# Softmax attention in a four-layer transformer kernel: projected values of four batches in one PSUM bank

## The chip, the cores and the metric

The kernel runs on one core of a Trainium2 chip. The metric is the device time of one launch in microseconds (us). The engines of the core are named PE (TensorE, matmuls; PEld is its weight loading), DVE (VectorE), ACT (ScalarE), POOL (GpSimd) and SP (SyncE, which here issues all DMAs).

## The reference, cut to what matters

The program is four layers, each an attention over a context followed by a feed-forward part, with a residual sum after each; 64 batches of 64 rows of 256 numbers, all in float32 from the host. The change lies in the attention of the third layer:

```
def _L2_xattn_ref(query, key_value, Wq, bq, Wk, bk, Wv, bv, Wo, bo):
    Q = query @ Wq.T + bq
    K = key_value @ Wk.T + bk
    V = key_value @ Wv.T + bv
    Q = Q.reshape(B, S, NUM_HEADS, HEAD_DIM).transpose(0, 2, 1, 3)
    K = K.reshape(B, T, NUM_HEADS, HEAD_DIM).transpose(0, 2, 1, 3)
    V = V.reshape(B, T, NUM_HEADS, HEAD_DIM).transpose(0, 2, 1, 3)
    scale = 1.0 / np.sqrt(HEAD_DIM).astype(np.float32)
    scores = jnp.einsum('bhsd,bhtd->bhst', Q, K) * scale
    attn = jax.nn.softmax(scores, axis=-1)
    ctx = jnp.einsum('bhst,bhtd->bhsd', attn, V)
    ctx = ctx.transpose(0, 2, 1, 3).reshape(B, S, D_MODEL)
    return ctx @ Wo.T + bo
...
    x = x + _L2_xattn_ref(_layernorm(x, axis=-1), ctx_2048, L2_xattn_Wq, L2_xattn_bq, L2_xattn_Wk, L2_xattn_bk, L2_xattn_Wv, L2_xattn_bv, L2_xattn_Wo, L2_xattn_bo)
```

Here there are 16 heads of 16 numbers, 64 query rows and 64 context rows in each batch.

## The kernel before

The stages of the four layers run one after the other, each in a block of its own that ends with a barrier of all engines. X, the residual stream, stays in SBUF as 32 tiles of 128 rows (two batches a tile). `softmax_attention` works in 8 groups g of 4 tiles, so 8 batches a group. Each engine's program is written out by hand and runs in steps: `rounds` calls `step(g, w)` for g from 0 to 8. Step g makes the front of group g (normalised rows turned, queries, keys and values projected) and the back of group g - 1 (scores, softmax, weighted sums, output projection), interleaved in six slots i = 0 to 5. Semaphores join the engines.

In one step PE does, slot by slot (bg is g - 1; tiles of bg are numbered 0 to 3):

- slot 0: `z_turned(g)`, the transposes of the normalised rows into both banks of psG; it waits until all values of the group before have been taken out of psG (`v_taken`);
- slot 1: scores of tile 1, turn of tile 0's weights, projection of the queries, weighted values of tile 0;
- slot 2: scores of tile 2, `turn_out` of tile 0 (transposes of the attention output into psF), turn of tile 1, projection of the keys, weighted values of tile 1, `project_out` of tile 0 (output projection, also in psF);
- slot 3: scores 3, `turn_out` 1, turn 2, then the values of group g that `V_AT[3]` lists, weighted values 2, `project_out` 1;
- slot 4: `turn_out` 2, turn 3, the values that `V_AT[4]` lists, weighted values 3, `project_out` 2;
- slot 5: scores of tile 0 of group g, `turn_out` 3, the values that `V_AT[5]` lists, `project_out` 3.

psG is two PSUM banks. `values_of(g, b)` on PE projects the values of one batch b: four matmuls (two chunks of the depth, and the even and the odd heads on the two halves of the partitions), which fill 128 columns of bank b % 2. Each float32 matmul stands as two records in the trace, so a batch is 8 records. From b = 2 on it waits until the batch that used this bank two before has been taken. `values_of` on DVE (line 2406) takes each batch with two instructions, one for each half of the partitions, which add the bias and write into VB, the tile that the weighted values read one step later.

DVE's slot order is: largest score and shift of a tile (`max_and_shift`, lines 2415 and 2420), then in slot 5 before, in slots 3 and 4 ahead of what follows, the values; then the reciprocal and the scaled output AO (lines 2438, 2442), the residual sum out of psF (`all_X`, line 2447), and in slot 3 the normalisation of the next group's rows (line 697). psF is one bank, so `turn_out` of a tile waits for the residual sum of the tile before it (`x_done`).

ACT copies psG and psF into SBUF (ZT, QT, KT, AT), copies the turned weights (line 1035) and takes the exponent (line 2549). SP loads the context of a group (CG, line 2369) as soon as the values of the group before are projected (`v_used`), and expands the keys (KX, 32 DMAs in two halves, line 996) as soon as they are in KT.

Of the kernel before, what the change touches and what calls it, by code (L numbers as in the profile page):

```python
# [8 lines left out]
ALU = mybir.AluOpType  # L9
# [5 lines left out]
P = 128  # L15
B, L, D = 64, 64, 256
N = B * L
T = N // P
G = 4
NG = T // G  # L20
KC = D // P
# [3 lines left out]
NH, DH = 16, 16  # L25
# [43 lines left out]
def held(engine, value):  # L69

    return value if isinstance(value, int) else engine.snap(value)

def spread(ap, dim, n):

    return ap.unsqueeze(dim).to_broadcast(list(ap.shape[:dim]) + [n] + list(ap.shape[dim:]))
# [571 lines left out]
def is_group(g):  # L647

    return not isinstance(g, int) or 0 <= g < NG
# [262 lines left out]
BG = 2 * G  # L912
# [1417 lines left out]
def softmax_attention(nc, io, X, CT, ident, KX, VB):  # L2330


    V_AT = [[], [], [], [0, 1, 2], [3, 4, 5], [6, 7]]
    with ExitStack() as ctx:
        s = Scope(nc, ctx, "satt")
        WQ, WK, WV, WO = (s.sb(x, [P, KC, D]) for x in ("WQ", "WK", "WV", "WO"))
        bq, bk = s.sb("bq", [P, KC]), s.sb("bk", [P, KC])
        bv, bo = s.sb("bv", [P, D]), s.sb("bo", [P, D])
# [5 lines left out]
        heads = Heads(nc, s, ident, KX, VB)  # L2344
# [3 lines left out]
        CG = s.sb("CG", [P, KC, G * P])  # L2348
# [4 lines left out]
        psG = s.ps("psG", [P, 2, 512])  # L2353
# [6 lines left out]
        with nc.Block() as block:  # L2360

            @block.sync
            def _(sp):
                def front(g, w):
                    at, vs, ks = (held(sp, v) for v in (g * (G * P), g * BG, g * 6 + 6))
                    free = heads.free_after(sp, g)

                    sp.wait_ge(v_used, vs)
                    sp.dma_start(CG[:], CT[:, :, bass.ds(at, G * P)]).then_inc(c_in, 16)
                    sp.wait_ge(taken, ks)  # L2370
                    heads.expand(sp, g, lambda rows, c, half: KT[rows, c, half * HG:(half + 1) * HG], free)

                rounds(sp, lambda g, w: front(g, w) if is_group(g) else None, NG)
# [19 lines left out]
            @block.vector  # L2393
            def _(dve):
                v = nc.vector

                def values_of(g, w, b):

                    dve.wait_ge(v_used, g * BG + b + 1)
                    if b == 0 and later(g, 2):  # L2400

                        dve.wait_ge(heads.valued, g * G - G)
                    for hp in range(2):
                        rows = slice(hp * L, (hp + 1) * L)
                        take = lambda x: x.rearrange("p (i h d) -> p i h d", h=2, d=DH)[:, :, hp, :]
                        v.tensor_tensor(heads.VB[rows, w, b, :, hp, 0:DH],
                                        psG[rows, b % 2, 0:D // 2].rearrange("p (i d) -> p i d", d=DH),
                                        take(bv[rows, :]), ALU.add).then_inc(v_taken, 1)

                def max_and_shift(g, i):  # L2410
                    t = g * G + i
                    p = i % 2
                    S = heads.psS[:].rearrange("p c (h t) -> p (c h) t", t=L)
                    dve.wait_ge(heads.scored, t + 1)
                    v.tensor_reduce(mx[:, p], S, AX.X, ALU.max).then_inc(maxed, 1)  # L2415

                    if later(g, 1) or i > 1:
                        dve.wait_ge(heads.turned, 2 * t - 2)
                    dve.wait_ge(maxed, t + 1)
                    v.tensor_tensor(heads.PB[:, p], S, spread(mx[:, p], 2, L), ALU.subtract).then_inc(  # L2420
                        heads.s_taken, 1)

                def step(g, w):
                    bg = g - 1
                    for i in range(G + 2):
                        if is_group(bg) and 1 <= i < G:
                            max_and_shift(bg, i)
                        if is_group(g) and i == G + 1:

                            max_and_shift(g, 0)  # L2430
                        if is_group(g):
                            for b in V_AT[i]:
                                values_of(g, w, b)
                        if is_group(bg) and 1 <= i <= G:
                            t = bg * G + i - 1
                            p = (i - 1) % 2
                            dve.wait_ge(heads.valued, t + 1)
                            v.reciprocal(rs[:, p], heads.out()[:, :, DH]).then_inc(inverted, 1)
                            dve.wait_ge(inverted, t + 1)
                            if later(bg, 1) or i > 2:  # L2440
                                dve.wait_ge(ao_turned, t - 1)
                            v.tensor_tensor(AO[:, p], heads.out()[:, :, 0:DH], spread(rs[:, p], 2, DH),
                                            ALU.mult).then_inc(heads.o_taken, 1)
                        if is_group(bg) and i >= 2:
                            t = bg * G + i - 2
                            dve.wait_ge(projected, t + 1)
                            v.tensor_tensor(X[:, t, :], psF[:, 0:D], X[:, t, :], ALU.add).then_inc(x_done, 1)  # L2447

                        if is_group(g + 1) and i == 1:
                            norm.take_stats(dve, g + 1)  # L2450
                        if is_group(g + 1) and i == 3:
                            dve.wait_ge(used, g * 6 + 2)
                            norm.normalise(dve, g + 1, Z)

                norm.on_vector(dve, 0, Z)
                rounds(dve, step, NG)

            @block.tensor
            def _(pe):

                def z_turned(g):
                    pe.wait_ge(norm.normed, g * G + G)
                    for k in range(KC):

                        pe.wait_ge(v_taken, g * 2 * BG)
                        for j in range(G):
                            mm = nc.tensor.transpose(psG[:, k, j * P:(j + 1) * P], Z[:, j, k * P:(k + 1) * P], ident[:])
                        mm.then_inc(used, 1)
# [9 lines left out]

                def values_of(g, b):

                    if b < 2:
                        pe.wait_ge(taken, g * 6 + 5 + b)
                    else:
                        pe.wait_ge(v_taken, g * 2 * BG + 2 * (b - 1))
                    for k in range(KC):
                        for hp in range(2):
                            own_heads = WV[:, k, :].rearrange("p (i h d) -> p i h d", h=2, d=DH)[:, :, hp, :]
                            mm = nc.tensor.matmul(psG[hp * L:(hp + 1) * L, b % 2, 0:D // 2],
                                                  CG[:, k, b * L:(b + 1) * L], own_heads, start=(k == 0),
                                                  stop=(k == KC - 1), skip_group_check=True)  # L2490
                    mm.then_inc(v_used, 1)

                def turn_out(g, j):
# [17 lines left out]
                def step(g, w):  # L2511
                    bg, bw = g - 1, 1 - w
                    if is_group(bg):
                        pe.wait_ge(v_taken, (bg + 1) * 2 * BG)
                    for i in range(G + 2):
                        if is_group(bg) and 1 <= i < G:
                            heads.scores(pe, bg, bw, i)
                        if is_group(g) and i == G + 1:

                            pe.wait_ge(taken, g * 6 + 4)  # L2520
                            heads.scores(pe, g, w, 0)
                        if is_group(bg) and i >= 2:
                            turn_out(bg, i - 2)
                        if is_group(bg) and 1 <= i <= G:
                            heads.turn(pe, bg, i - 1)
                        if is_group(g):
                            if i == 0:
                                z_turned(g)
                            if i == 1:
                                project(g, 0, WQ, ZT)  # L2530
                            if i == 2:
                                pe.wait_ge(c_in, g * 16 + 16)
                                project(g, 1, WK, CG)
                            for b in V_AT[i]:
                                values_of(g, b)
                        if is_group(bg) and 1 <= i <= G:
                            heads.values(pe, bg, bw, i - 1)
                        if is_group(bg) and i >= 2:
                            project_out(bg, i - 2)
# [973 lines left out]
```

## Time and profile before

| | us |
|---|---|
| three runs | 2091.5, 2098.03, 2098.66 (median 2098.03) |
| the profiled execution, own time | 2095.7 |
| its span, first to last instruction | 2093.8 |
| PE busy over the span | 1423.5 (68%) |
| DVE busy | 1382.9 (66%) |
| ACT busy | 1120.2 (54%) |
| first transposes of the softmax attention stage (line 2467) | start 1366.46 |
| its last residual sum (line 2447) | start 1679.64 |

The span is that of the profiled execution alone; the own time lies 1.9 us above it. Times within the trace are counted from the start of the span. An engine's busy share is a mean over stages with different limits; the stage that is changed lasts some 313 us of the 2093.8.

### The profile page before, as it was taken

What the parts mean: (1) busy time and instruction counts of PE and PEld (TensorE: products, weight loads), DVE (VectorE), ACT (ScalarE), POOL (GpSimd) and SP (SyncE); (2) the same over time, 40 slices, a digit from 0 to 9 for tenths busy, and PEclk for the clock granted to TensorE, in tenths of its full rate; (3) what the DMA queues carried; (4) which work ended last, traced back from release to release, by engine and by line L of the source; (5) the groups of instructions that cost most, each with busy time, mean ns of one, the idle gap of its engine ahead of it and who ended that gap; (6) DMA issues with size and microseconds to landing.
All of it is one profiled execution on the core that took longest, in us unless ns stands there. A gap on an engine that the chain in (4) does not pass through costs nothing. (4 is left out here: it accounts for less than half of the span.)

```text
span 2093.8 us, 33634 instructions
## 1 busy us (share of the span) xinstructions
PE 1423.5 (68%) x11186; PEld 871.1 (42%) x11186; DVE 1382.9 (66%) x2946; ACT 1120.2 (54%) x1552; POOL 498.2 (24%) x903
## 2 busy tenths in 40 slices
PE   3339999999569965988616666368998836675111
PEld 3315555555357742444411333235555522443010
DVE  6647878878244533587667999435565557874896
ACT  4517777777411213665527889523343426886454
POOL 4412233333310032111013343100101011211663
PEclk9999999999879986999855667679999958887555
DMA  5653555555310002333110000011101030000111
GB/s 168 203 123 76 127 128 128 134 127 133 69 46 0 0 5 40 67 66 67 37 64 1 0 1 0 26 31 27 36 24 37 12 106 1 1 1 9 42 50 41
DMA packets 100486, 118.01 MB, mean 56 GB/s; under 512 B 33825, under 2 KB 86249, under 8 KB 95757
## 3 DMA queue, kind: packets, MB, share of 16 engines
q1 hardware_dynamic: 100364, 116.48, 22.1%
q8 instruction: 66, 1.08, 0.2%
q14 instruction: 56, 0.45, 0.1%
HBM read 80.07 MB, written 22.88 MB: 49 GB/s over the span
## 5 line engine op out<-in xcount | busy, mean ns | idle before, releaser
L610 DVE TENSOR_REDUCE ratt_nmax<-ratt_psS 128x2 f32<-128x512 f32 x512 | 318.1, 683 | 95.7 <-PE ratt_psS L502 95.4
L576 ACT ACTIVATE ratt_E<-ratt_psT 128x1024 f32<-128x1024 f32 x256 | 255.0, 1023 | 108.7 <-PE ratt_psT L524 108.7
L502 PE MATMUL ratt_psS<-ratt_K,ratt_Q 72*128 72x256 bf16 x1024 | 204.1, 283 | 42.0 <-DMA ratt_K<-context_parts 36.8
L524 PE MATMUL ratt_psT<-ratt_Q,ratt_K 75*128 75x256 bf16 x1024 | 195.8, 275 | 4.9 <-DMA ratt_Q<-ratt_rows 4.6
L537 PE MATMUL ratt_psO<-ratt_E,ratt_V 128*32 128x256 f32 x2048 | 137.9, 387 | 0.7 <-ACT ratt_E L576 0.7
L502 PEld LDWEIGHTS ratt_psS<-ratt_K,ratt_Q 72*128 72x128 bf16 x1024 | 80.0, 99 | 138.2 <-issue 65.4
L524 PEld LDWEIGHTS ratt_psT<-ratt_Q,ratt_K 75*128 75x128 bf16 x1024 | 99.4, 98 | 22.7 <-DMA ratt_Q<-ratt_rows 5.0
L3388 PE MATMUL final_psT<-final_identh,final_Z 128*128 128x128 f16 x64 | 8.2, 310 | 110.7 <-ACT final_Z L3422 110.7
L1008 PE MATMUL gatt_psS<-heads_KX,gatt_QT 128*64 128x512 f32 x256 | 68.2, 657 | 12.2 <-DMA heads_KX<-all_CT 12.2
L2415 DVE TENSOR_REDUCE satt_mx<-satt_psS 128x16 f32<-128x1024 f32 x32 | 39.0, 1219 | 56.4 <-PE satt_psS L1008 56.4
L2190 PE MATMUL nffn_psH<-nffn_W,nffn_QT 128*128 128x512 bf16 x128 | 55.8, 585 | 29.1 <-ACT nffn_H L2269 20.3
L537 PEld LDWEIGHTS ratt_psO<-ratt_E,ratt_V 128*32 128x32 f32 x2048 | 53.6, 109 | 50.4 <-issue 27.4
L892 ACT COPY sffn_XS<-sffn_psG 128x512 f32<-128x512 f32 x8 | 4.7, 586 | 124.6 <-PE sffn_psG L841 124.6
L1008 PE MATMUL satt_psS<-heads_KX,satt_QT 128*64 128x512 f32 x256 | 65.1, 631 | 8.2 <-DMA heads_KX<-satt_KT 6.9
L1260 DVE SCALAR_TENSOR_TENSOR gatt_PB<-gatt_psS,gatt_PB 128x512 f32<-128x512 f32 x64 | 43.0, 689 | 38.4 <-PE gatt_psS L1008 36.8
L2382 POOL TENSOR_TENSOR all_X<-all_X,satt_bo 128x1024 f32<-128x1024 f32 (+1 forms) x8 | 18.9, 2360 | 202.3 <-DVE all_X L2447 202.3
L2561 ACT COPY satt_AT<-satt_psF 128x256 f32<-128x256 f32 x32 | 11.9, 373 | 99.9 <-PE satt_psF L2498 99.9
L2847 PE MATMUL gffn_psG<-gffn_WG,gffn_QT 128*128 128x512 bf16 x128 | 48.3, 467 | 23.4 <-DVE gffn_H L2744 20.9
L2744 DVE SCALAR_TENSOR_TENSOR gffn_H<-gffn_psU,gffn_uwu,gffn_S 128x512 f32<-128x512 f32 x64 | 45.8, 744 | 26.2 <-ACT gffn_S L2919 25.5
L858 PE MATMUL sffn_psH<-sffn_XS,sffn_W 128*128 128x256 f32 x256 | 59.6, 392 | 3.8 <-ACT sffn_XS L892 3.8
L867 PE MATMUL sffn_psO<-sffn_W,sffn_H 128*128 128x256 f32 x256 | 57.4, 382 | 4.4 <-ACT sffn_H L902 4.4
L2220 PE MATMUL nffn_psO<-nffn_W,nffn_HT 128*128 128x256 bf16 x256 | 47.6, 349 | 18.5 <-DVE all_X L2109 17.2
(472 smaller groups left out, 3706.9 us busy)
## 6 DMA issues: line engine op xcount, KB each, us to landing
ratt_Q<-z_parts SPq DMA_DIRECT2D x32, 576.0 KB
ratt_K<-context_parts SPq DMA_DIRECT2D x96, 192.0 KB
gatt_V<-in_ctx_dram SPq DMA_DIRECT2D x16, 512.0 KB, 6.1
z_parts<-prep_ZS SPq DMA_DIRECT2D x48, 128.0 KB, 2.6
context_parts<-prep_CS SPq DMA_DIRECT2D x48, 128.0 KB, 2.3
head_sums<-ratt_O SPq DMA_DIRECT2D x64, 72.0 KB
all_X<-in_x_dram SPq DMA_DIRECT2D x8, 512.0 KB
prep_C<-in_ctx_dram SPq DMA_DIRECT2D x8, 512.0 KB
```

Of the source, the lines that this page charges most:

```text
L502: mm = nc.tensor.matmul(psS[:, RING[h], c * D:(c + 1) * D], Q9[0:R, buf, h, k % 2, c * P:(c + 1) * P], K9[0:R, buf, h, k % 2, :], start=Tr ...
L524: mm = nc.tensor.matmul(psT[:, p % 2, e, c, :], K9[0:RM, buf, h, u, c * P:(c + 1) * P], Q9[0:RM, buf, h, u, :], start=True, stop=True)
L537: mm = nc.tensor.matmul(psO[32 * g:32 * g + 32, q, :], V9[:, b, c, q * 4 + g, :], E[:, 2 * b + q, g, c, :], start=(c == 0), stop=(c == KC ...
L576: nc.scalar.activation(E[:, 2 * b + p // 2, 2 * (p % 2):2 * (p % 2) + 2], psT[:, p % 2], ACT.Exp, scale=SCALE).then_inc(exped, 1)
L610: nc.vector.tensor_reduce(nmax[:, k % 2, h, :], psS[:, RING[h]].rearrange("p (c t) -> p c t", c=2), AX.X, ALU.max, negate=True).then_inc(m ...
L858: mm = nc.tensor.matmul(psH[:, f % 2, ff, :], W1[:, k, c * P:(c + 1) * P], XS[:, k, :], start=(k == 0), stop=(k == KC - 1))
L867: mm = nc.tensor.matmul(psO[:, b, :], H[:, c, b * P:(b + 1) * P], W2[:, c, :], start=(c == 0), stop=(c == FC - 1))
L1008: mm = self.nc.tensor.matmul(self.psS[b * L:(b + 1) * L, c, :], self.QT[:, w, c, at:at + L], self.KX[:, j // 2, c, :, key:key + L], start= ...
L2190: nc.tensor.matmul(psH[:, j % 2, cols], QT[:, g % 2, k, j * P:(j + 1) * P], W1[:, k, cols], start=(k == 0), stop=False)
L2220: mm = nc.tensor.matmul(psO[:, j % 2, 0:D], HT[:, j % 2, n, :], W2[:, n, :], start=(n == 0), stop=(n == FF // P - 1))
L2744: v.scalar_tensor_tensor(H[:, g % 2, j, h * HALF:(h + 1) * HALF], psU[:, h, :], uwu[:, g % 2, j:j + 1], S[:, h, :], ALU.mult, ALU.mult).th ...
L2847: nc.tensor.matmul(psG[:, h, :], QT[:, g % 2, k * G + j, :], WG[:, k, cols], start=(k == 0), stop=(k == KC - 1))
```

## The change

Eight batches of a group are no longer projected one at a time into alternate banks. Four of them (HB = 4) are projected into the four quarters of one bank of psG, first batches 0 to 3 into bank 0 in slot 3, then batches 4 to 7 into bank 1 in slot 4; slot 5 has none. PE waits once for each four, for ACT's copy of the keys out of that bank, and signals once (`v_used` counts 2 a group in place of 8). DVE takes each four with two instructions of 512 columns on 64 partitions, in place of eight of 128 columns (`v_taken` counts 4 a group in place of 16). The number of matmuls is the same.

```
-    V_AT = [[], [], [], [0, 1, 2], [3, 4, 5], [6, 7]]
+    V_AT = [[], [], [], [0], [1], []]
+    HB = BG // 2
...
-                    at, vs, ks = (held(sp, v) for v in (g * (G * P), g * BG, g * 6 + 6))
+                    at, vs, ks = (held(sp, v) for v in (g * (G * P), g * 2, g * 6 + 6))
...
-                    dve.wait_ge(v_used, g * BG + b + 1)
+                    dve.wait_ge(v_used, g * 2 + b + 1)
...
-                        v.tensor_tensor(heads.VB[rows, w, b, :, hp, 0:DH],
-                                        psG[rows, b % 2, 0:D // 2].rearrange("p (i d) -> p i d", d=DH),
-                                        take(bv[rows, :]), ALU.add).then_inc(v_taken, 1)
+                        v.tensor_tensor(heads.VB[rows, w, b * HB:(b + 1) * HB, :, hp, 0:DH],
+                                        psG[rows, b, :].rearrange("p (n i d) -> p n i d", n=HB, d=DH),
+                                        spread(own, 1, HB), ALU.add).then_inc(v_taken, 1)
...
-                        pe.wait_ge(v_taken, g * 2 * BG)
+                        pe.wait_ge(v_taken, g * 4)
...
-                    if b < 2:
-                        pe.wait_ge(taken, g * 6 + 5 + b)
-                    else:
-                        pe.wait_ge(v_taken, g * 2 * BG + 2 * (b - 1))
-                    for k in range(KC):
-                        for hp in range(2):
...
+                    pe.wait_ge(taken, g * 6 + 5 + b)
+                    for n in range(HB):
+                        at = (b * HB + n) * L
+                        for k in range(KC):
+                            for hp in range(2):
...
-                        pe.wait_ge(v_taken, (bg + 1) * 2 * BG)
+                        pe.wait_ge(v_taken, (bg + 1) * 4)
```

Below are PE's rows of slots 3 to 5 of step 1 and the transposes that open step 2, in the kernel before. A row gives the line, the operation, out<-in by tile names, the shape of the output and how many stand in a row; psS are scores, psP turned weights, psO weighted values, psF the output, psG the front.

```order
L1023 MATMUL satt_psP<-all_ident,satt_PB 128x128 x8
L2488 MATMUL satt_psG<-satt_WV,satt_CG 64x128 x12
L1044 MATMUL satt_psO<-heads_VB,satt_PT 64x34 x16
L2507 MATMUL satt_psF<-satt_WO,satt_AT 128x256 x2
L2498 MATMUL satt_psF<-all_ident,satt_AO 128x128 x2
L1023 MATMUL satt_psP<-all_ident,satt_PB 128x128 x8
L2488 MATMUL satt_psG<-satt_WV,satt_CG 64x128 x12
L1044 MATMUL satt_psO<-heads_VB,satt_PT 64x34 x16
L2507 MATMUL satt_psF<-satt_WO,satt_AT 128x256 x2
L1008 MATMUL satt_psS<-heads_KX,satt_QT 64x512 x4
L2498 MATMUL satt_psF<-all_ident,satt_AO 128x128 x2
L2488 MATMUL satt_psG<-satt_WV,satt_CG 64x128 x8
```

The same place in the changed kernel:

```order
L1023 MATMUL satt_psP<-all_ident,satt_PB 128x128 x8
L2488 MATMUL satt_psG<-satt_WV,satt_CG 64x128 x16
L1044 MATMUL satt_psO<-heads_VB,satt_PT 64x34 x16
L2507 MATMUL satt_psF<-satt_WO,satt_AT 128x256 x2
L2498 MATMUL satt_psF<-all_ident,satt_AO 128x128 x2
L1023 MATMUL satt_psP<-all_ident,satt_PB 128x128 x8
L2488 MATMUL satt_psG<-satt_WV,satt_CG 64x128 x16
L1044 MATMUL satt_psO<-heads_VB,satt_PT 64x34 x16
L2507 MATMUL satt_psF<-satt_WO,satt_AT 128x256 x2
L1008 MATMUL satt_psS<-heads_KX,satt_QT 64x512 x4
L2498 MATMUL satt_psF<-all_ident,satt_AO 128x128 x2
L2507 MATMUL satt_psF<-satt_WO,satt_AT 128x256 x2
```

Slots 3 and 4 have 16 value matmuls in place of 12, and in slot 5 nothing stands between the transposes of the output and its projection.

DVE's rows for the same slots of the kernel before, from the shift of tile 3 on:

```order
L2420 TENSOR_TENSOR satt_PB<-satt_psS,satt_mx 128x1024
L2406 TENSOR_TENSOR heads_VB<-satt_psG,satt_bv 64x8x16 x6
L2438 RECIPROCAL satt_rs<-satt_psO 128x16
L2442 TENSOR_TENSOR satt_AO<-satt_psO,satt_rs 128x256
L2447 TENSOR_TENSOR all_X<-satt_psF,all_X 128x256
L697 TENSOR_SCALAR satt_Z<-all_X,satt_mv,satt_rstd 128x256 x4
L2406 TENSOR_TENSOR heads_VB<-satt_psG,satt_bv 64x8x16 x6
```

and of the changed kernel, where its lines are one higher:

```order
L2421 TENSOR_TENSOR satt_PB<-satt_psS,satt_mx 128x1024
L2407 TENSOR_TENSOR heads_VB<-satt_psG,satt_bv 64x32x16 x2
L2439 RECIPROCAL satt_rs<-satt_psO 128x16
L2443 TENSOR_TENSOR satt_AO<-satt_psO,satt_rs 128x256
L2448 TENSOR_TENSOR all_X<-satt_psF,all_X 128x256
L697 TENSOR_SCALAR satt_Z<-all_X,satt_mv,satt_rstd 128x256 x4
L2407 TENSOR_TENSOR heads_VB<-satt_psG,satt_bv 64x32x16 x2
```

Six narrow instructions became two wide ones at the same place of the queue; the four of slot 5 are gone.

## Rows read from the trace of the kernel before

**Rows 1.** One step by windows: us, busy PE, PEld, DVE, ACT, POOL, clock, DMA, GB/s.

```profile
1510.25:1546.72 36.47, 33.02 (x305) 19.99 (x305) 21.54 (x49) 13.62 (x22) 3.58 (x3) 1.00 0.11 30
```

**Rows 2.** Timeline, PE, slots 3 to 5: start, us, records merged, [idle before <-releaser].

```profile
1530.28 1.09 PE L2488 MATMUL satt_psG<-satt_WV,satt_CG 128*64 128x128 f32 x16
1532.27 0.66 PE L2488 MATMUL satt_psG<-satt_WV,satt_CG 128*64 128x128 f32 x8 [0.90 <-DVE heads_VB L2406]
1532.76 1.08 PE L1044 MATMUL satt_psO<-heads_VB,satt_PT 128*64 128x34 f32 x32
1533.77 1.13 PE L2507 MATMUL satt_psF<-satt_WO,satt_AT 128*128 128x256 f32 x4
1535.63 0.41 PE L2498 MATMUL satt_psF<-all_ident,satt_AO 128*128 128x128 f32 x2 [0.73 <-DVE all_X L2447]
...
1536.86 1.09 PE L2488 MATMUL satt_psG<-satt_WV,satt_CG 128*64 128x128 f32 x16
...
1538.71 1.07 PE L1044 MATMUL satt_psO<-heads_VB,satt_PT 128*64 128x34 f32 x32
...
1540.78 1.94 PE L1008 MATMUL satt_psS<-heads_KX,satt_QT 128*64 128x512 f32 x8
1542.65 0.44 PE L2498 MATMUL satt_psF<-all_ident,satt_AO 128*128 128x128 f32 x2
...
1544.04 1.13 PE L2507 MATMUL satt_psF<-satt_WO,satt_AT 128*128 128x256 f32 x4
1546.72 1.06 PE L2467 MATMUL satt_psG<-all_ident,satt_Z 128*128 128x128 f32 x8 [1.55 <-DVE heads_VB L2406]
```

**Rows 3.** Timeline, DVE, the same step, slots 3 and 5.

```profile
1531.62 1.97 DVE L2406 TENSOR_TENSOR heads_VB<-satt_psG,satt_bv 64x128 f32<-64x128 f32 x6
1533.88 0.26 DVE L2438 RECIPROCAL satt_rs<-satt_psO 128x16 f32<-128x16 f32 x1 [0.29 <-PE satt_psO L1044]
1534.18 0.42 DVE L2442 TENSOR_TENSOR satt_AO<-satt_psO,satt_rs 128x256 f32<-128x256 f32 x1
1535.06 0.42 DVE L2447 TENSOR_TENSOR all_X<-satt_psF,all_X 128x256 f32 x1 [0.46 <-PE satt_psF L2507]
...
1544.10 1.23 DVE L2420 TENSOR_TENSOR satt_PB<-satt_psS,satt_mx 128x1024 f32<-128x1024 f32 x1
1545.23 1.24 DVE L2406 TENSOR_TENSOR heads_VB<-satt_psG,satt_bv 64x128 f32<-64x128 f32 x4
```

**Rows 4.** Timeline, ACT, slot 5 of the step.

```profile
1543.12 0.37 ACT L2561 COPY satt_AT<-satt_psF 128x256 f32<-128x256 f32 x1 [5.52 <-PE satt_psF L2498]
```

**Rows 5.** Costliest groups: an instruction of 512 columns from PSUM, in another stage.

```profile
L1260 DVE SCALAR_TENSOR_TENSOR gatt_PB<-gatt_psS,gatt_PB 128x512 f32<-128x512 f32 x64 | 43.0, 689 | 38.4 <-PE gatt_psS L1008 36.8
```

**Rows 6.** Timeline, SP: expansion of the keys, step 0 and step 4.

```profile
1379.13 20.44 SPq L996 DMA_DIRECT2D heads_KX<-satt_KT  x32
...
1525.95 20.12 SPq L996 DMA_DIRECT2D heads_KX<-satt_KT  x32
```

**Rows 7.** Timeline, PE, end of step 0 and start of step 1.

```profile
1390.83 3.46 PE L1008 MATMUL satt_psS<-heads_KX,satt_QT 128*64 128x512 f32 x8 [6.88 <-DMA heads_KX<-satt_KT]
1394.10 1.06 PE L2488 MATMUL satt_psG<-satt_WV,satt_CG 128*64 128x128 f32 x16
1398.11 1.94 PE L2467 MATMUL satt_psG<-all_ident,satt_Z 128*128 128x128 f32 x8 [2.95 <-DVE heads_VB L2406]
1399.98 3.68 PE L1008 MATMUL satt_psS<-heads_KX,satt_QT 128*64 128x512 f32 x8
```

**Rows 8.** Timeline, DVE, the same place.

```profile
1395.58 1.23 DVE L2420 TENSOR_TENSOR satt_PB<-satt_psS,satt_mx 128x1024 f32<-128x1024 f32 x1
```

**Rows 9.** Windows in steps 0 and 1; columns as in Rows 1.

```profile
1383.00:1384.00 1.00, 0.72 (x8) 0.42 (x8) 0.76 (x4) 0.00 (x0) 0.00 (x0) 0.84 0.10 24
...
1400.00:1403.50 3.50, 3.50 (x9) 0.75 (x8) 0.00 (x0) 0.59 (x1) 0.00 (x0) 0.50 0.42 155
```

**Rows 10.** Timeline, PE, start of step 8, the last.

```profile
1655.45 1.94 PE L1008 MATMUL satt_psS<-heads_KX,satt_QT 128*64 128x512 f32 x8 [1.36 <-DVE heads_VB L2406]
```

More of the change, by code:

```diff
@@ L2404, in values_of @@
                         rows = slice(hp * L, (hp + 1) * L)
-                        take = lambda x: x.rearrange("p (i h d) -> p i h d", h=2, d=DH)[:, :, hp, :]
-                        v.tensor_tensor(heads.VB[rows, w, b, :, hp, 0:DH],
-                                        psG[rows, b % 2, 0:D // 2].rearrange("p (i d) -> p i d", d=DH),
-                                        take(bv[rows, :]), ALU.add).then_inc(v_taken, 1)
+                        own = bv[rows, :].rearrange("p (i h d) -> p i h d", h=2, d=DH)[:, :, hp, :]
+                        v.tensor_tensor(heads.VB[rows, w, b * HB:(b + 1) * HB, :, hp, 0:DH],
+                                        psG[rows, b, :].rearrange("p (n i d) -> p n i d", n=HB, d=DH),
+                                        spread(own, 1, HB), ALU.add).then_inc(v_taken, 1)
                 def max_and_shift(g, i):
@@ L2479, in values_of @@
                 def values_of(g, b):
-                    if b < 2:
-                        pe.wait_ge(taken, g * 6 + 5 + b)
-                    else:
-                        pe.wait_ge(v_taken, g * 2 * BG + 2 * (b - 1))
-                    for k in range(KC):
-                        for hp in range(2):
[L2487 to L2490, printed above, removed]
+                    pe.wait_ge(taken, g * 6 + 5 + b)
[3 more added lines that the diff above has]
+                            for hp in range(2):
+                                own_heads = WV[:, k, :].rearrange("p (i h d) -> p i h d", h=2, d=DH)[:, :, hp, :]
+                                mm = nc.tensor.matmul(psG[hp * L:(hp + 1) * L, b, n * (D // 2):(n + 1) * (D // 2)],
+                                                      CG[:, k, at:at + L], own_heads, start=(k == 0),
+                                                      stop=(k == KC - 1), skip_group_check=True)
                     mm.then_inc(v_used, 1)
```

## The prediction

> **What bounds the kernel now.** I read the stage's timeline first, engine by engine, then one step as a window, then each wait of PE in it. Steps 2 to 6 repeat within 0.3 us. A step lasts 36.47 us, in which PE is busy 33.02 us at the full clock and DVE 21.54 us [rows 1]: PE sets the pace, and time is won only where PE stands idle or does less. The matmuls stay the same, so only the gaps count. There are four in a step, and they add to 3.5 us: 0.90 us in slot 3, where PE's third batch waits for DVE to empty its bank; 0.73 us before the transposes of tile 2, where psF is held until the residual sum of tile 1; some 0.3 us in slot 4, of the same kind as the first; and 1.55 us before the next step's transposes, which wait for the last values of slot 5 [rows 2]. That last one is the largest because DVE takes those values behind the shift of tile 0, which ends at 1545.3, and needs 1.24 us for the four instructions [rows 3].
>
> **The change part by part, in one such step.** I follow PE and DVE from 1530.28 on, with the durations of before.
>
> Slot 3. Four batches follow one another: one takes 0.49 us (1532.27 to the next matmul at 1532.76), so the weighted values start at 1530.28 + 2.0 = 1532.28, 0.48 us earlier, and `project_out` 1 at 1533.29 [rows 2]. DVE starts later: the sixteen records show 1.09 us, two more batches make 2.07, and 0.16 us lie between PE's end and DVE's start (1533.77 + 1.13 to 1535.06), so the first wide instruction starts at 1532.51 in place of 1531.62 [rows 2, 3]. The wide instruction of 512 columns on 64 partitions isn't in the trace. The nearest row, 512 columns out of PSUM, takes 0.69 us [rows 5]; an upper bound is four narrow ones, 1.31 us (six take 1.97, so 0.33 each) [rows 3]. I take 0.69, since it is the same number of columns. The narrow ones follow each other 0.04 us after the end, so the pair ends at 1533.93; reciprocal, AO and the residual sum follow with the spacings of before (0.30, then 0.42 at most), the last at about 1534.67, in place of 1535.06: 0.4 us earlier [rows 3]. That releases `turn_out` 2.
>
> Slot 4. Between PE's first value record and the weighted values lie 1.85 us now [rows 2]; four batches without a wait need 2.0. That loses 0.15 us. DVE's pair ends about 1540.2, its AO by 1540.9, and `turn_out` 3 asks for it after 1542.4: covered by 1.5 us.
>
> Slot 5. Scores take 1.87 us to the next start, at 1542.65 now [rows 2]. `turn_out` 3 is followed by ACT's copy 0.47 us later, of 0.37 us [rows 4]; `project_out` 3 can then start 0.05 us after it, 0.87 us behind `turn_out`, in place of 1.39: 0.5 us won, though the value matmuls that covered this copy are gone and PE now waits some 0.5 us there. `project_out` to the next start takes 1.06 us, and the transposes of the next step then start at once, because the values of both banks were taken in slot 4: 3.80 us after the scores' start, in place of 5.94. That is 2.14 us won.
>
> What is late next: the scores of tile 1, which follow the transposes by 0.99 us, need the shift of tile 0, which ends 4.55 us after the scores of tile 0 started [rows 2, 3]. They are asked for after 4.79: a cover of 0.2 us, so hardly more could be won there. Queues of SP and POOL keep their order. The expansion of the keys takes 20.12 us of SP from 1525.95 on, and the load of CG stands behind it, so its earlier release changes nothing; it isn't needed before the key projection of the next step. In step 0 the first half of the keys had landed 11.7 us after SP began (PE waited for it), and here the scores ask for it after 14.7 [rows 6, 7]: covered by 3 us.
>
> Sum of a steady step: 0.4 - 0.15 + 2.14 = 2.4 us, and with four narrow ones' price for the wide instruction, which delays the residual sum of slot 3 by 2 x 0.58, 1.2 us. Six steps (1 to 6) end this way: 14.4; the ends are 7.4 at that price, and 15 if the spacings come out 0.1 us shorter.
>
> Step 0 to 1. The scores wait for the keys until 1390.83, as before. The two batches behind them (from 1394.10) are gone, and the transposes no longer wait until 1398.11 for them. The scores of tile 1 then start when the shift of tile 0 ends at 1396.8, not at 1399.98: 3.1 us won [rows 7, 8]. What follows ran at half the clock (0.50 from 1400 to 1403.5); after a burst like this one, with a gap of 1.4 us in it, the clock had fallen at 1383 to 1384 as well [rows 9], so I expect it to be low for most of that work again. If it stayed high, these scores would take 1.94 us and not 3.68 [rows 2, 7], some 1.9 us more with what follows. I take 3.5, between 3.1 and 5.0.
>
> Step 7 to 8. The scores wait for the values until 1655.45 [rows 10]. Without them they start when the shift ends; in the steady step the values end 1.14 us behind it [rows 3], so that much is won, and slots 3 and 4 give 0.2: 1.3 us, at the upper price of the wide instruction 0.1.
>
> Together 3.5 + 14.4 + 1.3 = 19.2 us; the ends are 10.6 and 21.3. Nothing behind the stage has a time of its own: the next stage's loads are issued behind the barrier, so it all moves forward. The profiled execution would go from 2095.7 to 2076.5. It lies 2.3 us under the median of the runs, 2098.0; from that the forecast is 2078.8, I say 2079.
>
> **Rivals.**
>
> (a) The wide instruction costs four narrow ones. The 64-partition shape with runs of 16 columns into VB could be paid by the run. Against it stands that the narrow ones write the same runs. It gives 10.6 us: 2087.
>
> (b) Coarser grain loses. PE's gaps close, but DVE starts 0.9 us later in slot 3, and the reciprocal, AO and the residual sum that frees psF are queued behind the pair. If the pair takes D us longer than my 1.42, a step loses D in slot 3, and D beyond a cover of 1.3 us in slots 4 and 5, since the residual sum of tile 2 then delays the shift of tile 0. The whole gain is gone at D = 2.2, a wide instruction of 1.8 us. At 2.2 us each (D = 3.0) a step loses 4.7 and gains 2.4: 3.5 - 13.8 - 3.4 = -13.7, slower, 2112. Against it: 1.8 us is over twice the row of that size. The Trainium skill, Perfetto Trace Analysis, section Optimizing Scalar/DVE Operations, speaks for this side: where the vector engine isn't saturated but causes bubbles on others, break instructions up. DVE here is busy 59% and does cause PE's gaps, so the rule would have the change go the wrong way. The trace of before disagrees in part: the largest gap comes from which slot the last values stand in, not from their size, and the timing above has the wide pair end only 0.3 us after the six narrow ones did.
>
> (c) Another wait takes the place. Likeliest are the keys: if their first half landed 16 us after SP's start and not 11.7, the scores of slot 5 would wait 1.3 us and a step would keep 1.1; six steps 6.6 and 4.8 for the two ends make 11.4, 2087, and later landings bring it within no change. Every issue would have to be over a third slower than the rows show.
>
> (d) The clock stays up in step 1: 1.5 us more, 2077. It lies within the forecast's own range.
>
> That the change doesn't do what it says (the transposes still wait for values) can nearly be excluded: the last pair ends some 4 us ahead of them.
>
> **How the numbers follow.** Forecast with (d): 0.82, with its own range 2074 to 2084, since three runs of one kernel differ by 7 us. (a) 0.07, (c) 0.07, (b) 0.04. The range 2071 to 2088 takes in (a) and the near end of (c). About 0.5% (10.5 us) is what a measurement of this kernel can tell from no change; (a) and the nearer (c) lie at that edge. Faster by over 0.5%: 0.86; within 0.5%: 0.10; slower: 0.04.
>
> **What would show it.** A steady step of 34.1 us. The wide instruction near 0.69 us. No wait of the transposes (now line 2468) for the values in steps 2 to 7, and PE idle for about 0.5 us before `project_out` 3, for ACT. The wait for the residual sum in slot 4 stays near 0.7 us. Wrong if a step stays above 35.5 us: then look at which wait stands before `turn_out` 2, the scores of slot 5 or the transposes.

## The result and the profile after

The changed kernel takes 2074.59 us (median of 4 runs, 2071.94 to 2077.64) against 2095.30 us of the kernel before (4 runs): a ratio of 0.9902, interval 0.9875 to 0.9930, so 20.7 us less. Its profiled execution took 2076.88 us, with a span of 2075.0 us, where the one before took 2095.7 and 2093.8. The stage, from its first transposes to its last residual sum, went from 313.2 us to 288.9.

The busy times of the page, engine by engine:

```profile
PE 1414.2 (68%) x11165; PEld 872.5 (42%) x11186; DVE 1367.7 (66%) x2850; ACT 1119.1 (54%) x1552; POOL 496.5 (24%) x903
```

PE is busy 9 us less than before and DVE 15 us; their shares of the span are the same to the per cent. A steady step by windows, with the columns of [rows 1]:

```profile
1498.80:1532.37 33.57, 32.30 (x306) 20.15 (x305) 19.57 (x37) 13.50 (x22) 3.58 (x3) 1.00 0.12 33
```

The step is 2.90 us shorter than in [rows 1]. PE's idle part went from 3.45 to 1.27 us, and its busy time fell by 0.7 us though the matmuls are the same. DVE's busy time fell by 1.97 us.

The timeline of PE, in the columns of [rows 2], at the start of step 1, in slots 3 to 5 of a steady step, and in the last step:

```profile
1393.26 3.36 PE L1008 MATMUL satt_psS<-heads_KX,satt_QT 128*64 128x512 f32 x8 [8.80 <-DMA heads_KX<-satt_KT]
1396.55 1.09 PE L2468 MATMUL satt_psG<-all_ident,satt_Z 128*128 128x128 f32 x8
1399.19 1.94 PE L1008 MATMUL satt_psS<-heads_KX,satt_QT 128*64 128x512 f32 x8 [1.55 <-DVE satt_PB L2421]
...
1518.80 1.97 PE L2488 MATMUL satt_psG<-satt_WV,satt_CG 128*64 128x128 f32 x32
1520.60 1.08 PE L1044 MATMUL satt_psO<-heads_VB,satt_PT 128*64 128x34 f32 x32
1521.60 1.13 PE L2507 MATMUL satt_psF<-satt_WO,satt_AT 128*128 128x256 f32 x4
1523.54 0.41 PE L2498 MATMUL satt_psF<-all_ident,satt_AO 128*128 128x128 f32 x2 [0.81 <-DVE all_X L2448]
...
1524.77 1.97 PE L2488 MATMUL satt_psG<-satt_WV,satt_CG 128*64 128x128 f32 x32
1526.56 1.07 PE L1044 MATMUL satt_psO<-heads_VB,satt_PT 128*64 128x34 f32 x32
...
1528.63 1.94 PE L1008 MATMUL satt_psS<-heads_KX,satt_QT 128*64 128x512 f32 x8
1530.50 0.44 PE L2498 MATMUL satt_psF<-all_ident,satt_AO 128*128 128x128 f32 x2
1531.40 1.13 PE L2507 MATMUL satt_psF<-satt_WO,satt_AT 128*128 128x256 f32 x4 [0.46 <-ACT satt_AT L2561]
1532.37 1.04 PE L2468 MATMUL satt_psG<-all_ident,satt_Z 128*128 128x128 f32 x8
1533.33 1.94 PE L1008 MATMUL satt_psS<-heads_KX,satt_QT 128*64 128x512 f32 x8
...
1633.77 1.94 PE L1008 MATMUL satt_psS<-heads_KX,satt_QT 128*64 128x512 f32 x8 [0.78 <-DVE satt_PB L2421]
```

Of the four gaps in [rows 2], three are gone: before the third batch of slot 3, its like in slot 4, and the 1.55 us before the transposes, which now follow `project_out` at once (1532.37). The fourth stayed, 0.81 us before `turn_out` 2, for the residual sum of tile 1. A new one of 0.46 us stands before `project_out` 3, for ACT's copy. The gap of slot 4 in the kernel before, which [rows 2] leave out, is this one:

```profile
1538.23 0.66 PE L2488 MATMUL satt_psG<-satt_WV,satt_CG 128*64 128x128 f32 x8 [0.27 <-DVE heads_VB L2406]
```

The timeline of DVE in slot 3, at the end of slot 4, and the shift of tile 0 in slot 5:

```profile
1520.91 1.41 DVE L2407 TENSOR_TENSOR heads_VB<-satt_psG,satt_bv 64x512 f32<-64x512 f32 x2 [0.68 <-PE satt_psG L2488]
1522.35 0.26 DVE L2439 RECIPROCAL satt_rs<-satt_psO 128x16 f32<-128x16 f32 x1
1522.64 0.42 DVE L2443 TENSOR_TENSOR satt_AO<-satt_psO,satt_rs 128x256 f32<-128x256 f32 x1
1522.98 0.41 DVE L2448 TENSOR_TENSOR all_X<-satt_psF,all_X 128x256 f32 x1
...
1528.51 0.42 DVE L2443 TENSOR_TENSOR satt_AO<-satt_psO,satt_rs 128x256 f32<-128x256 f32 x1
1528.86 0.42 DVE L2448 TENSOR_TENSOR all_X<-satt_psF,all_X 128x256 f32 x1
...
1531.94 1.23 DVE L2421 TENSOR_TENSOR satt_PB<-satt_psS,satt_mx 128x1024 f32<-128x1024 f32 x1
```

DVE starts its pair later than its six in [rows 3], but ends it in time: the residual sum is done at 1523.39, 1.79 us after `project_out` 1 started. In [rows 2, 3] it was done 1.71 us after, so it moved forward with PE. The wide instruction, all 32 of it in the stage (min, median and max in ns):

```profile
L2407 DVE TENSOR_TENSOR heads_VB<-satt_psG,satt_bv x32: 682/689/695, 1382.8 to 1628.0; 64x512 f32<-64x512 f32 x32
```

### The profile page after: what moved, and what is told of

It reads as the page before. It is cut to its first block and busy times, and to the rows that moved or that the text cites. A ratio compares the mean times of both kernels' runs of the same rounds, so it can differ in the third digit from the quotient of the medians.

```text
span 2075.0 us, 33469 instructions
## 1 busy us (share of the span) xinstructions
PE 1414.2 (68%) x11165; PEld 872.5 (42%) x11186; DVE 1367.7 (66%) x2850; ACT 1119.1 (54%) x1552; POOL 496.5 (24%) x903
## 5 line engine op out<-in xcount | busy, mean ns | idle before, releaser
L502 PE MATMUL ratt_psS<-ratt_K,ratt_Q 72*128 72x256 bf16 x1024 | 205.1, 285 | 40.5 <-DMA ratt_K<-context_parts 34.9
L1260 DVE SCALAR_TENSOR_TENSOR gatt_PB<-gatt_psS,gatt_PB 128x512 f32<-128x512 f32 x64 | 43.1, 689 | 42.8 <-PE gatt_psS L1008 41.2
```

Of the source, the lines that this page charges most:

```text
L502: mm = nc.tensor.matmul(psS[:, RING[h], c * D:(c + 1) * D], Q9[0:R, buf, h, k % 2, c * P:(c + 1) * P], K9[0:R, buf, h, k % 2, :], start=Tr ...
```

## The experiments

The question was which half of the change pays: where the values stand (none in slot 5), or how they are taken (four batches a bank, wide instructions); and how near the grain came to costing more than it gives. All ratios are against the kernel before, run beside it: its median was 2097.81 us (14 runs) for the first four kernels of the table and 2094.51 us (11 runs) for the last four. The ratios are those on record; the quotient of the two medians differs from them by up to 0.0006.

| kernel | us | ratio (95%) | stage, us | steady step, us |
|---|---|---|---|---|
| before, again | 2098.41 (1 run) | | 312.7 | 36.47 |
| place alone | 2090.07 | 0.9968 (0.9953 to 0.9982) | 303.7 | 35.52 |
| changed, narrow takes | 2085.65 | 0.9942 (0.9922 to 0.9962) | 300.3 | 34.7 and 36.3 |
| changed, slots 3 and 5 | 2083.80 | 0.9938 (0.9917 to 0.9959) | 299.7 | 35.0 |
| changed, again | 2074.30 | 0.9905 (0.9888 to 0.9921) | 288.7 | 33.56 |
| takes three times | 2127.39 | 1.0157 (1.0141 to 1.0173) | 339.5 | 41.4 and 40.5 |
| turn first | 2066.66 | 0.9861 (0.9846 to 0.9877) | 282.0 | 32.68 |
| transposes early | 2064.81 | 0.9857 (0.9839 to 0.9874) | 281.5 | 32.57 |

**The kernel before, again.** Nothing is edited.

> The kernel before, profiled a second time. Between the two profiles shown, the softmax attention stage (first transposes, line 2467, to last residual sum, line 2447) lost 24.2 us, while the stages ahead of it ended 2.6 us later and those behind it took 2.8 us longer. If those 5.4 us belong to the single executions, the stage lasts 313.2 us again (within 1) and the stages around it differ from the first profile of this same kernel by 1 to 4 us. If the change itself moved them, this kernel again has them short: the stage ahead starts its last line near where it did, and the stretch behind the stage lasts 414.2 us within 0.5.

The stage lasts 312.7 us, against 313.2 in the first profile. It starts 1.4 us later (1367.88), and the stretch behind it takes 415.9 us, 1.7 more, so shifts of this size outside the stage come with the execution and not with an edit. The steady step is 36.47 us to the hundredth. Step 1 is not: its scores of tile 1, at half the clock for all of their 3.68 us in [rows 7], took 2.54 us here. So the place of the low clock in step 1 differs between two executions of one kernel.

**Place alone.** The kernel before, with all eight narrow batches in slots 3 and 4:

```
-    V_AT = [[], [], [], [0, 1, 2], [3, 4, 5], [6, 7]]
+    V_AT = [[], [], [], [0, 1, 2, 3], [4, 5, 6, 7], []]
```

> Only the placing of the change: values of four batches in slot 3 and of four in slot 4, none in slot 5, but still one batch at a time in alternate banks with narrow instructions. Theory A (the next step's transposes no longer queue behind the values of slot 5; this is most of the gain): slot 5 wins 2.2 us a step, slots 3 and 4 lose 0.65 each because the fourth batch waits for DVE as the third did, so a step of 35.6 us, and with some 5 us at the first step the time is about 10 us under before (0.995). Theory B (the gain is the shorter time on DVE of wide instructions): as DVE has the same instructions as before, no gain, 1.000, step 36.5 us.

Measured: 0.9968 and a step of 35.52 us, so 0.95 of the 2.90. The step is the one expected; the time is 7.7 us under before, where some 10 were expected. PE's timeline in this kernel:

```profile
1525.61 1.30 PE L2488 MATMUL satt_psG<-satt_WV,satt_CG 128*64 128x128 f32 x16 [0.91 <-DVE heads_VB L2406]
...
1532.21 1.30 PE L2488 MATMUL satt_psG<-satt_WV,satt_CG 128*64 128x128 f32 x16 [0.27 <-DVE heads_VB L2406]
...
1535.40 1.94 PE L1008 MATMUL satt_psS<-heads_KX,satt_QT 128*64 128x512 f32 x8
...
1539.14 1.04 PE L2467 MATMUL satt_psG<-all_ident,satt_Z 128*128 128x128 f32 x8
```

From the scores to the transposes it takes 3.74 us, as in the changed kernel (1528.63 to 1532.37): the whole gain of slot 5 is there. The waits for a free bank (0.91 and 0.27 us) are there too, and slots 3 and 4 are longer by the batches that moved into them. DVE issues the same instructions as before, and the kernel is faster all the same.

**Narrow takes.** The changed kernel, with eight instructions of 128 columns for each bank instead of the pair (the counts on `v_taken` go back with them):

```
-                    for hp in range(2):
...
+                    for n in range(HB):
+                        for hp in range(2):
...
+                            v.tensor_tensor(heads.VB[rows, w, b * HB + n, :, hp, 0:DH],
+                                            psG[rows, b, n * (D // 2):(n + 1) * (D // 2)].rearrange(
+                                                "p (i d) -> p i d", d=DH), own, ALU.add).then_inc(v_taken, 1)
```

> The change with PE as it is (four batches to a bank, one wait) but DVE takes each batch with narrow instructions again, eight in a row. Theory A with the terms of the prediction: eight narrow ones last 2.6 us and two wide ones 1.41, so the residual sum that frees psF comes 1.2 us later in slot 3 and a step loses that; in slot 4 the same 1.2 us are under a cover of 1.3 to 1.5 us and cost nothing. Step 34.8 us, about 16 us under before (0.992). Theory B (it is DVE's time): all of the gain but some 5 us at the first step is gone, step 36.3 us or more, 0.997. If the cover in slot 4 isn't there, a step loses 2.4 us and lasts 36.0.

Measured: 0.9942. DVE's row, PE's rows, and windows (the last two are a step each):

```profile
1490.66 2.53 DVE L2408 TENSOR_TENSOR heads_VB<-satt_psG,satt_bv 64x128 f32<-64x128 f32 x8 [0.67 <-PE satt_psG L2489]
```

```profile
1488.56 1.97 PE L2489 MATMUL satt_psG<-satt_WV,satt_CG 128*64 128x128 f32 x32
...
1494.42 0.41 PE L2499 MATMUL satt_psF<-all_ident,satt_AO 128*128 128x128 f32 x2 [1.93 <-DVE all_X L2449]
...
1495.63 3.60 PE L2489 MATMUL satt_psG<-satt_WV,satt_CG 128*64 128x128 f32 x32
```

```profile
1494.40:1495.60 1.20, 1.18 (x10) 1.06 (x10) 1.16 (x4) 0.68 (x2) 0.00 (x0) 1.00 0.10 24
1495.60:1499.10 3.50, 3.50 (x37) 3.47 (x36) 0.00 (x0) 0.77 (x2) 0.00 (x0) 0.51 0.12 28
1539.59:1574.27 34.68, 32.29 (x305) 20.15 (x304) 21.43 (x49) 13.50 (x22) 3.58 (x3) 1.00 0.11 30
1574.27:1610.52 36.25, 33.95 (x306) 21.82 (x305) 21.43 (x49) 13.50 (x22) 3.58 (x3) 0.95 0.11 30
```

Eight narrow ones take 2.53 us, 1.12 more than the pair's 1.41, and the wait before `turn_out` 2 grows by exactly that, from 0.81 to 1.93 us: in slot 3 each us of taking is a us of the step. That is the step of 34.68, and what the expectation had. In two of the seven steps that have this wait (1.83 to 1.94 us), the third and the sixth, something more followed: in the third, 1.2 us behind the wait, the granted clock stood at 0.51, so at the lower level of 1.2 GHz, and the value matmuls of slot 4 took 3.60 us where they take 1.97 at the full clock. In the sixth step they took 3.56. The time gained is 12 us, not the 16 expected; these two falls are 3.2 us of the difference. In slot 4 the same 1.12 us cost nothing: from the scores to the transposes it takes 3.75 us, as in the changed kernel.

**Slots 3 and 5.** The changed kernel, with the second half of the batches, still wide, back in slot 5:

```
-    V_AT = [[], [], [], [0], [1], []]
+    V_AT = [[], [], [], [0], [], [1]]
```

> The change with the second four batches in slot 5 and none in slot 4. Theory A: slot 5 is as long as before (the values are taken behind the shift of tile 0, the pair ends 6.0 us after the scores began, transposes at 6.1 in place of 5.94), slot 3 keeps its 0.6 us, and slot 4 without values is bound by ACT's copy of the turned weights and wins 1.1. Step 35.0 us, first step without gain, in all some 10 us under before (0.995), and a wait of the transposes for the values of over 1 us in each step. Theory B: DVE's time is as short as with the change, so the same time as the change, 0.990.

Measured: 0.9938, a step of 35.0 us. PE's rows:

```profile
1533.94 1.94 PE L1008 MATMUL satt_psS<-heads_KX,satt_QT 128*64 128x512 f32 x8
...
1536.17 1.97 PE L2488 MATMUL satt_psG<-satt_WV,satt_CG 128*64 128x128 f32 x32
1538.07 1.13 PE L2507 MATMUL satt_psF<-satt_WO,satt_AT 128*128 128x256 f32 x4
1540.03 1.06 PE L2468 MATMUL satt_psG<-all_ident,satt_Z 128*128 128x128 f32 x8 [0.83 <-DVE heads_VB L2407]
```

The wait of [rows 2] for the values is back, 0.83 us, and the scores come 6.09 us ahead of the transposes, not 3.74. DVE does the same work here as in the changed kernel, and half of the gain of a step (1.43 of 2.90 us) is lost. The expectation had the step right, and the wait too long, at over 1 us.

**The changed kernel, again.** Nothing is edited.

> The changed kernel once more. Theory A: the stage lasts 289 us (within 2) from its first transposes to its last residual sum, as in the first profile, and the time is 18 to 24 us under before, since what the stages around it did (412 to 418 us behind the stage in the profiles so far) varies with the execution and not with the change. If the 2.8 us lost behind the stage are the change's own, they show again: 416.5 us or more behind the stage.

Measured: 0.9905, 20.2 us under before, with a stage of 288.7 us, both as expected. Behind the stage it took 416.2 us, under the 416.5 that would have spoken for a loss of the change's own, but by little. In this execution the first transposes of step 1 ran slowly, 1.97 us, and the scores behind them at the full clock, 1.94.

**Takes three times.** The changed kernel; each pair of wide instructions is issued three times, the later ones behind a wait for the former:

```
+                    for again in range(3):
+                        if again:
+                            dve.wait_ge(v_taken, g * 12 + b * 6 + 2 * again)
```

> The change with each pair of wide instructions issued three times (the same values written again), to test the break-even of rival (b): D = 2.9 us more on DVE in slots 3 and 4. By the prediction's formula a step loses D in slot 3 and 1.5 us of it in slot 4 beyond the cover, 4.4 us, and gains 2.9: a step of 38.0 us, and with 5 us won at the first step the time is some 7 us over before (1.003). If the wait before the transposes of tile 2, then 3.7 us, also lets PE's clock fall in each step (a wait of 1.93 us was followed by half the clock in three of six steps of the run with narrow takes), each step loses 1.6 to 3 us more: 40 us, and 17 to 25 us over before (1.008 to 1.012). If coarser grain costs nothing (PE's other work covers it), a step stays at 34 us.

Measured: 1.0157, clearly slower, and by more than was expected. DVE's row and PE's rows:

```profile
1539.49 4.29 DVE L2410 TENSOR_TENSOR heads_VB<-satt_psG,satt_bv 64x512 f32<-64x512 f32 x6 [0.68 <-PE satt_psG L2491]
```

```profile
1545.01 0.66 PE L2501 MATMUL satt_psF<-all_ident,satt_AO 128*128 128x128 f32 x2 [3.70 <-DVE all_X L2451]
1545.47 1.92 PE L1023 MATMUL satt_psP<-all_ident,satt_PB 128*128 128x128 f32 x8
1547.31 3.23 PE L2491 MATMUL satt_psG<-satt_WV,satt_CG 128*64 128x128 f32 x32
...
1556.11 0.41 PE L2501 MATMUL satt_psF<-all_ident,satt_AO 128*128 128x128 f32 x2 [1.74 <-DVE all_X L2451]
1556.98 2.07 PE L2510 MATMUL satt_psF<-satt_WO,satt_AT 128*128 128x256 f32 x4 [0.46 <-ACT satt_AT L2564]
```

The pair takes 2.88 us longer. The wait in slot 3 grows by 2.89 us, and slot 5 has one of 1.74, since 2.88 exceeds the cover of slot 4: in the changed kernel the residual sum of tile 2 ends at 1529.28, and `turn_out` 3 starts at 1530.50, which leaves 1.22. The turns and values behind the long wait run at the lower clock (0.50 granted from 1545.0 to 1549.5): 1.92 us for 1.05, and 3.2 for 1.97, so 2.1 more. `project_out` 3 behind the second wait takes 2.07 us for 1.13, 0.9 more. Together 2.9 + 1.7 + 2.1 + 0.9 = 7.6, and 33.57 + 7.6 = 41.2 us of the 41.47 of this step (1517.38 to 1558.85). In the steps of 40.5 us `project_out` 3 ran at the full clock, 1.13 us. The three of six steps in the expectation were a wrong count of mine: in the run with narrow takes the first step is as long as the slow ones, 36.27 us, but its value matmuls of slot 4 took 1.97 us.

**Turn first.** The changed kernel, with the turn of a slot's weights (and ACT's copy of it) ahead of `turn_out`, so that PE works on the turn while DVE finishes the residual sum:

```
-                        if is_group(bg) and i >= 2:
-                            turn_out(bg, i - 2)
                         if is_group(bg) and 1 <= i <= G:
                             heads.turn(pe, bg, i - 1)
+                        if is_group(bg) and i >= 2:
+                            turn_out(bg, i - 2)
```

> The change, and on top PE turns a tile's weights ahead of the output transposes of the tile before, with ACT's two copies exchanged to match, so that the 0.8 us in slot 4 in which PE waits for the residual sum are filled. Theory A (PE's gaps are what is left to win): a step of 32.8 us, the stage 5 to 6 us shorter than with the change alone, 1.5 us of it in the last step, the time 25 us under before (0.988). If the gap only moves (to the weighted values, which then wait for ACT's copy of the turned weights), a step stays at 33.5.

Measured: 0.9861, a step of 32.68 us. PE's rows at that place:

```profile
1552.57 1.13 PE L2507 MATMUL satt_psF<-satt_WO,satt_AT 128*128 128x256 f32 x4
1553.53 1.04 PE L1023 MATMUL satt_psP<-all_ident,satt_PB 128*128 128x128 f32 x8
1554.50 0.41 PE L2498 MATMUL satt_psF<-all_ident,satt_AO 128*128 128x128 f32 x2
```

`turn_out` 2 no longer waits: the 0.81 us that the change had left were a matter of order. The stage is 6.9 us shorter than in the first profile of the changed kernel, a little more than the 5 to 6 expected.

**Transposes early.** The kernel of turn first, with the next step's transposes ahead of `project_out` 3, so that they cover ACT's copy:

```
-                            if i == 0:
+                            if i == 0 and isinstance(g, int) and g == 0:
                                 z_turned(g)
...
+                        if i == G + 1 and is_group(g + 1):
+                            z_turned(g + 1)
                         if is_group(bg) and i >= 2:
                             project_out(bg, i - 2)
```

> As the run with the weights turned first, and the next group's transposes stand ahead of the last output projection of a step, under ACT's copy, which fills the last gap of 0.46 us. The prediction said that hardly more could be won there, because the scores of tile 1 need the shift of tile 0: theory A expects 0.1 us a step (PE then waits 0.4 us at these scores for DVE), the same time as the run before it within 1 us. If the shift is no limit, a step is 0.46 us shorter and the stage 3 us.

Measured: 0.9857 and 32.57 us, 0.11 us a step less; in the times the two can't be told apart. PE's row:

```profile
1558.79 1.94 PE L1008 MATMUL satt_psS<-heads_KX,satt_QT 128*64 128x512 f32 x8 [0.64 <-DVE satt_PB L2421]
```

The 0.46 us of waiting for ACT are gone, and 0.64 us of waiting for the shift of tile 0 stand in their place. Both of these last kernels beat the changed one and the one before.

## Why the prediction was right, point by point

**The sum.** Forecast 2079 us, measured 2074.59, inside the range of 2071 to 2088 and at the lower edge of the forecast's own, 2074 to 2084. The forecast's case (PE's gaps close, the step shortens) is what the rows show. Its step of 34.1 us came out at 33.57. The size was forecast too small: the stage won 24.2 us, where the sum was 19.2 and its upper end 21.3. Of these 5 us, 3.0 are six steps of 2.90 in place of 2.4, 1.7 the first step and 0.4 the last. That the time is only 4.4 us off is in part luck, since 3.5 us of the stage's gain don't show in it.

**Slot 3.** Forecast 0.4 us. From the first value matmul to `turn_out` 2 it took 5.35 us (1530.28 to 1535.63 in [rows 2]) and takes 4.74, so 0.61. Two terms are mis-sized. The four batches: I counted 2.0 us, four times the 0.49 of a single batch, and four in a row take 1.80 (1518.80 to 1520.60). By this `project_out` 1 comes earlier, and the first wide instruction, which starts 2.11 us behind the first value matmul where I had 2.23. The other is the step from AO to the residual sum, 0.34 us (1522.64 to 1522.98) where I took 0.42 at most. DVE's chain is the one that `turn_out` 2 waits for: neither the reciprocal nor what follows it on DVE waits for PE. The wide instruction is the 0.69 us of [rows 5].

**Slot 4.** Forecast a loss of 0.15; from `turn_out` 2 to the scores it went from 5.15 to 5.09, a gain of 0.06, by the same term. The forecast's cover of 1.5 us is that of AO, and it is 1.57 (1528.93 to 1530.50). But `turn_out` 3 also waits for the residual sum of tile 2, which ends later; this cover, the one that counts, is 1.22, and the forecast's account of slot 4 left it out.

**Slot 5.** Forecast 2.14; the scores now precede the transposes by 3.74 us where it was 5.94, so 2.20. The new wait for ACT is 0.46 us where I said some 0.5, and the scores of tile 1 have the cover of 0.2 us, no more: their 1533.33 lies 0.16 behind the end of the shift. Transposes early shows that bound.

**Step 0 to 1.** Forecast 3.5, between 3.1 and 5.0. From the scores of tile 0 to those of tile 2 it took 18.4 us and takes 13.2, so 5.2. Of this 3.2 are the vanished wait (1390.83 to 1399.98 in [rows 7] against 1393.26 to 1399.19), and 2.0 the clock, which was up from the scores of tile 1 on (1.94 us, not 3.68). So rival (d) came true. The second profiles of the two kernels give 3.7 (17.26 against 13.54), 3.1 for the wait and 0.6 for the clock: how much of this term the clock makes depends on where it was low in an execution of before.

**The last step.** Its scores start 4.68 us behind those of tile 0 and wait 0.78 us for the shift, as forecast, in place of the values. The gain is some 1.7 us, where I had 1.3.

**The whole.** Six steps at 2.90 make 17.4, with 5.2 and some 1.7 for the last step 24.3, which is the stage's 24.2. The time fell by 20.7, or by 20.2 beside the second run. The forecast let all behind the stage move forward by what the stage won. In the profiled executions the stretch behind it took 414.2 and 415.9 us before, 417.0 and 416.2 after, and 412.0 to 417.8 in the experiments; the stage began at 1366.5 and 1367.9 before, 1369.1 and 1365.1 after, and 1365.9 to 1370.3 in the experiments. Neither goes in an order with the edits. This scatter is large enough for the missing 3.5 us, but two profiles of each kernel don't settle whether some of them are lost behind the stage.

**The rivals.** (a) falls by the 689 ns. (c) falls: the only wait for keys is the 8.80 us of step 0. (b), that the coarser grain loses, has the right place and the wrong size here: takes three times shows that each us of the pair beyond today's is a us of slot 3, and that beyond the cover it costs twice. The second cost comes through `turn_out` 3, which waits for the residual sum of tile 2, and not through the shift of tile 0, as I had it. My price of it left out the clock: with a pair 2.88 us longer the kernel is 1.57% slower, some 33 us, where I had 14 for 3.0 us. The point from which it decides lies between the 1.12 us of narrow takes, still faster than before, and these 2.88; where, no run shows. The 2.2 that I gave left out the last step's loss, and with it my own formula gives 2.0; the clock behind the wait speaks for less. The Trainium skill, Perfetto Trace Analysis, section Optimizing Scalar/DVE Operations, says that breaking up instructions may let work be done sooner where the vector engine isn't saturated but causes bubbles on other engines; here the broken-up pair (narrow takes) left the bubble 1.12 us larger, so the measurement decides against it in this case.

**Place or width.** Neither alone. Place without width gives 0.95 us a step; of the 1.95 that it lacks, 1.18 are PE's two waits for a free bank. Four batches a bank with narrow takes gives 1.8 at the full clock and less behind the slower one. Wide takes with half of them in slot 5 gives 1.5. Two runs speak against the view that DVE's time as such is what counts: place alone has DVE's instructions of before and is faster, slots 3 and 5 has those of the change and gives up half of a step's gain.

## What to carry to other kernels

Where the pacing engine waits for another, look first at where the releasing instruction stands in its queue: here 1.24 us of values, taken behind a shift, left PE idle for 1.55 us a step, and moving a turn ahead of a wait gave another 0.4%. Widening an instruction pays where its whole duration lies in a chain that the pacing engine waits for, as in slot 3; it costs or gives nothing under a cover, as in slot 4, and the length of that cover is what to measure before making the grain coarser. Price a new wait of the matmul engine with the clock it may cost behind it, not with its own length alone.

## What the runs showed of the hardware that was not expected

In the run with narrow takes a pause of PE of 1.83 to 1.94 us stands between matmuls at the full clock in seven steps. In two of them it was followed, 1.2 us after its end, by a granted clock of 0.51 and 0.52. Behind the pauses of 3.60 to 3.70 us of takes three times the turns ran slowly in all seven steps, 1.68 to 1.92 us for 1.05. Its second pause, of 1.74 us, had a slow `project_out` 3 behind it (2.07 or 2.08 us for 1.13) in three of the seven. The pauses of some 0.8 us in the changed kernel (clock 1.00 from 1431 to 1633.77) and of 1.55 us in the kernel before (1.00 from 1437.32 to 1655.45) had no such fall behind them. A fall behind the shorter pauses cost 1.6 us, more than the 1.12 us by which the pause had grown.

A series of value matmuls costs some 0.05 us once, at its start: its first two records last 0.323 us and the others 0.273, behind a pause (1532.27) and without one (1543.02) alike. So one batch of eight records takes 0.49 us [rows 2], and four batches in one series take 1.80, not 1.96.
